# One Householder step on VectorE: h from beta and alpha, and the next column made ahead of the scaled pair

**Trace summary.** The page is one execution under the profiler, slowest core; times in us unless marked ns, Lnnn a source line. Parts: engine busy times, 40 slices in busy tenths (PEclk is TensorE's granted clock), DMA queues, the critical chain, the costliest instruction groups (busy, mean ns, idle before and its releaser), DMA issues. The chain is left out here.

```text
span 702.1 us, 14603 instructions; the slowest of 8 cores (698.7 to 702.1 us)
## 1 busy us (share of the span) xinstructions
PE 621.7 (89%) x4037; PEld 484.3 (69%) x4045; DVE 613.5 (87%) x3496; ACT 486.6 (69%) x1561; POOL 158.4 (23%) x528
## 2 busy tenths in 40 slices
PE   6999999999999999999938979868866878979996
PEld 4777888888898999999714434333345675757986
DVE  4999999999999999999899979997888878566776
ACT  0135888899998999898546857975935436686563
POOL 2434333333333333333240000000022640000000
PEclk9999999999999999999958988986988999999997
DMA  0792000000000000000000000000020000310001
GB/s 17 190 281 62 1 2 1 2 2 2 1 3 1 2 1 2 1 2 2 2 0 0 1 1 1 1 0 1 0 106 15 2 1 13 49 61 0 1 1 60
DMA packets 11279, 15.75 MB, mean 22 GB/s; under 512 B 2301, under 2 KB 6078, under 8 KB 10942
## 3 DMA queue, kind: packets, MB, share of 16 engines
q1 hardware_dynamic: 11198, 14.83, 7.7%
HBM read 12.73 MB, written 2.10 MB: 21 GB/s over the span
## 5 line engine op out<-in xcount | busy, mean ns | idle before, releaser
L131 PE MATMUL eig_pQ<-IAQ 128*128 128x256 bf16 x685 | 125.0, 272 | 0.3 <-PEq L149 0.3
L677 PE MATMUL eig_pD<-big,L_W 128*128 128x256 f32 (+1 forms) x306 | 90.9, 379 | 0.0
L131 PEld LDWEIGHTS eig_pQ<-IAQ 128*128 128x128 bf16 x685 | 79.4, 121 | 8.2 <-issue 0.5
L605 ACT ACTIVATE eig_mu<-eig_pS,tiny 128x1 f32<-128x1 f32 x126 | 32.9, 261 | 75.0 <-PE eig_pS L736 72.0
L941 DVE SCALAR_TENSOR_TENSOR eig_prod<-eig_shifts,eig_d,eig_R 128x64 f32<-128x64 f32 x256 | 61.3, 280 | 0.3
L948 DVE SCALAR_TENSOR_TENSOR eig_R<-eig_R,eig_ne,eig_prod 128x64 f32<-128x64 f32 x256 | 60.9, 280 | 0.1
L755 PE MATMUL eig_pP<-IAQ,eig_X 128*128 128x256 f32 (+62 forms) x252 | 57.0, 307 | 0.4
L507 POOL TENSOR_SCALAR eig_wxm<-eig_X,eig_gm,eig_floor 128x1 f32<-128x1 f32 x126 | 47.0, 373 | 34.3 <-DVE eig_X L360 31.1
L539 ACT ACTIVATE eig_hb<-x,eig_b_b,eig_b_r 128x128 f32<-128x128 f32 x128 | 52.4, 485 | 0.0
L1777 PE MATMUL ls_gates<-split,Wih_hi 128*128 128x256 f32 (+2 forms) x168 | 44.2, 339 | 8.6 <-ACT x L1876 4.7
L528 ACT ACTIVATE eig_R<-x,eig_b_nm 128x128 f32<-128x128 f32 x128 | 49.5, 392 | 0.0
(11 more groups left out here) (540 smaller groups left out, 1849.7 us busy)
## 6 DMA issues: line engine op xcount, KB each, us to landing
x<-in_Wih SPq DMA_DIRECT2D x1, 1024.0 KB, 6.4
x<-in_Whh SPq DMA_DIRECT2D x1, 1024.0 KB, 8.3
rest<-x SPq DMA_DIRECT2D x16, 64.0 KB, 2.4
x<-rest SPq DMA_DIRECT2D x1, 1024.0 KB, 5.7
out<-x SPq DMA_DIRECT2D x4, 256.0 KB, 2.5
L_W<-in_L_W SPq DMA_DIRECT2D x2, 128.0 KB
srow_i<-in_srow_i SPq DMA_DIRECT2D x1, 128.0 KB
x<-in_x SPq DMA_DIRECT2D x8, 0.5 KB, 10.8
```

Of the source, the lines that this page charges most:

```text
L131: nc.tensor.matmul(bank[:, 0:FILL], bits[:, 0:P], bits[:, 0:FILL], start=True, stop=True)
L677: last = nc.tensor.matmul(pD[j][:, first * P:(first + count) * P], T["L0_W1"][:, j * P:(j + 1) * P], big[:, bass.ds(of_pair(k, l) + first ...
```

**Old kernel.**

| what | value |
|---|---|
| time, median of 3 runs (lowest, highest) | 705.34 us (704.11, 705.49) |
| the profiled execution: its own time | 703.97 us |
| the same execution: span on the slowest core | 702.1 us |
| spans of the eight cores | 698.7 to 702.1 us |
| busy over the span: PE, DVE, ACT, POOL | 621.7, 613.5, 486.6, 158.4 us |
| reflection steps: first and last start of line 355, of 126 | 16.4 and 346.2 us |
| the stretch 60 to 120 us: PE, DVE, ACT, POOL busy | 59.71, 57.65, 48.68, 22.75 us |
| granted TensorE clock in that stretch | 1.00 |

**Computes.**

```python
def _L2_gnn_ref(features, A, W1, b1, W2, b2):
    deg = jnp.sum(A, axis=0) + jnp.sum(A, axis=1) - jnp.diagonal(A)
    d_inv_sqrt = jnp.where(deg > 0, jax.lax.rsqrt(deg), 0.0)
    L_norm = d_inv_sqrt[:, None] * (jnp.diag(deg) - A) * d_inv_sqrt[None, :]
    _, U = jnp.linalg.eigh(L_norm)
    agg = jnp.einsum('mn,bnd->bmd', U.T, features)
    h = jax.nn.relu(agg @ W1 + b1)
    return jnp.einsum('nm,bmd->bnd', U, h @ W2 + b2)
...
x = x + _L0_gnn_ref(...); x = x + _L1_gnn_ref(...); x = x + _L2_gnn_ref(...); x = x + _L3_gnn_ref(...)
```

**Modification.**

`half_alpha` = sg x alpha is no longer made; `h` is made from `beta` (= mu2 x sg) and `alpha`, where it was made from `mu2` and `half_alpha`. Some waits on VectorE's own results are drawn tighter (`sync()` for `sync(1)`), one falls away. The next column `X3[:, n + 1, 0:1]` now comes directly behind `xh`, and the scaled pair `scaled_` (that is `utcol` and `tau_au`) comes behind it, with a wait on `u_ready`.

```diff
@@ -237,8 +237,8 @@
-    mu, rmu, mu2, sg, half_alpha, beta, h, s_, dot, wcol, gm, xh, wxm, along_q = (
-        sb(n, [P, 1]) for n in ("mu", "rmu", "mu2", "sg", "half_alpha", "beta", "h", "along", "dot", "wcol", "gm", "xh", "wxm", "q"))
+    mu, rmu, mu2, sg, beta, h, s_, dot, wcol, gm, xh, wxm, along_q = (
+        sb(n, [P, 1]) for n in ("mu", "rmu", "mu2", "sg", "beta", "h", "along", "dot", "wcol", "gm", "xh", "wxm", "q"))
@@ -358,13 +358,10 @@
                 link.mark(nc.vector.scalar_tensor_tensor(mu2[:, :], rmu[:, :], sigma, mu[:, :], ALU.mult, ALU.add))
                 v.wait_ge(wx_ready, n + 1)
                 nc.vector.scalar_tensor_tensor(wx, X3[:, n, 2:3], from_wcol, from_half, ALU.mult, ALU.subtract).then_inc(wx_kept, 1)
-                link.sync(1)
-                link.mark(nc.vector.tensor_tensor(half_alpha[:, :], sg[:, :], alpha, ALU.mult))
-                link.sync(1)
+                link.sync()
                 link.mark(nc.vector.tensor_tensor(beta[:, :], mu2[:, :], sg[:, :], ALU.mult))
-                link.sync(1)
-                link.mark(nc.vector.scalar_tensor_tensor(h[:, :], mu2[:, :], half_alpha[:, :], sigma, ALU.mult, ALU.add))
-                link.sync(1)
+                link.sync()
+                link.mark(nc.vector.scalar_tensor_tensor(h[:, :], beta[:, :], alpha, sigma, ALU.mult, ALU.add))
                 nc.vector.scalar_tensor_tensor(X3[:, n + 1, 2:4], IAQ[:, n + 1:n + 2 + P:P], beta[:, :], X3[:, n, 0:4:3], ALU.mult, ALU.add).then_inc(u_ready, 1)
                 link.sync()
                 link.mark(nc.vector.reciprocal(hinv, h[:, :]))
@@ -373,10 +370,11 @@
                 v.wait_ge(below_made, gm_of(n))
                 link.sync(1)
                 link.mark(nc.vector.scalar_tensor_tensor(xh[:, :], xm, hinv, gm[:, :], ALU.mult, ALU.mult))
+                v.wait_ge(below_made, wxm_of(n))
+                link.sync()
+                nc.vector.scalar_tensor_tensor(X3[:, n + 1, 0:1], xh[:, :], s_[:, :], wxm[:, :], ALU.mult, ALU.subtract).then_inc(x_ready, 1)
+                v.wait_ge(u_ready, n + 1)
                 link.mark(nc.vector.tensor_tensor(scaled_[:, :], X3[:, n + 1, 2:4], hinv.broadcast_to([P, 2]), ALU.mult))
-                v.wait_ge(below_made, wxm_of(n))
-                link.sync(1)
-                nc.vector.scalar_tensor_tensor(X3[:, n + 1, 0:1], xh[:, :], s_[:, :], wxm[:, :], ALU.mult, ALU.subtract).then_inc(x_ready, 1)
                 background(turn, r, "d")
```

**Estimate beforehand.** The prediction took the reflection steps to be bound by one chain running almost wholly through VectorE's own results. A net 0.095 us over 126 steps made 12 us, and 705.3 + 12 gave about 717 us, range 708 to 724.

**Outcome.** The changed kernel takes 722.15 us (median of three runs, 722.01 to 724.74) against 705.34 us before. It is 16.8 us slower. Ratios, and the times of the experiments, leave out executions in a slower state into which any of these kernels can fall (with the old order put back two took 719.8 and 730.1 us, the others 705 to 706 us).

What follows compares the result with a forecast made beforehand.

Steps and rivals of the forecast that it cites:

- Removing half_alpha saves next to nothing: Reflection step, VectorE: beta takes half_alpha's place, h waits about 0.18 us for it; h, u, reciprocal stay to about 0.01 us.
- The swap lengthens the way from xh to q by 0.10 to 0.17 us: Tail of each step: q must wait 0.18 us for scaled, so xh to q goes from 0.46 to 0.56-0.63 us.
- the estimate that the column would start 0.25 to 0.32 us behind xh: Next column, now waiting for xh alone, starts 0.25 to 0.32 us behind it, at most 0.07 us earlier than before.
- Part of it is hidden in the wait for the root: Next step's wait for root mu: about 0.1 us of slack in the late step, little seen in middle steps.
- 0.095 us a step, 12 us in all, 717 us: Net growth of VectorE's chain taken over 126 steps, added to 705.3 us.
- The other side: Column 0.07 us earlier, mu sets most steps' pace: 0.05 us in 126 steps, 699 us; faster by over 0.2%: chance 0.08.

**Why the prediction was nearly right, and what was off.**

The main cause is the swap of the scaled pair and the next column. It makes VectorE's chain 0.124 us longer in each reflection step, 15.5 us of the 16.8 us: q reads the scaled pair and now stands right behind it. With the swap alone and the old way to h the kernel took 721.55 us, 1.0258 times the time before, the same as the whole change (1.0259); with the swap undone and the new way to h kept it took 705.79 us, ratio 1.0016.

- *Removing half_alpha saves next to nothing.* Right. Before, h waited 0.18 us for half_alpha, and beta was issued inside that wait; now beta stands in its place and h waits 0.18 us for beta. From the start of wx, the instruction ahead of this pair, to that of h it was 0.310 us and is 0.316 us. An instruction that fell away left the wait as long as it was.
- *The swap lengthens the way from xh to q by 0.10 to 0.17 us.* Right in kind, at the upper end in size: 0.511 us became 0.680 us, +0.169 us. The step that was off is the estimate that the column would start 0.25 to 0.32 us behind xh. It started 0.346 us behind it on average (median 0.32), where it had been 0.355 us with the scaled pair in between, so the column came practically no earlier. What held it at 0.32 us was the pair of waits in front of it, for xh and for the mask from GpSimd: with the second one moved in front of xh the distance fell to 0.25 us (whether the number of waits counts, or that this one is on another engine, is not shown). The mask itself was not late: in 95 of 126 steps it was done before xh started, and the column still came at 0.32 us. The kernel before had the same pair of waits and the same median of 0.32 us, so the scaled pair had stood in a gap that was there anyway.
- *Part of it is hidden in the wait for the root, so that 0.095 us is left of 0.10 to 0.17 us.* Right in kind, and more was hidden: 0.063 us, where the middle of that range less 0.095 makes 0.04. The reciprocal of the next step, which waits for the root, follows the update of A by 0.204 us where it had been 0.246; in the first 50 steps nothing changed there, in the last 25 it fell from 0.269 to 0.158 us. The rest was not foreseen: dot, which waits for TensorE, follows q by 0.080 us where it had been 0.101.
- *0.095 us a step, 12 us in all, 717 us.* The mis-sized term is this net: 0.169 less 0.063, plus about 0.02 us in small parts (most of it 0.015 us in front of s_, which waits for TensorE's products), is 0.124 us. That makes 15.5 us, and the whole came to 16.8 us. The range to 724 us held the median; one of the three executions, at 724.74 us, lay above it.
- *Slower TensorE clock on some cores.* Not foreseen. In the profiled execution, the slowest of the three, five of the eight cores ran some of the first steps at a granted clock of 0.50 (1.2 GHz). On the two slowest the first 25 steps took 3.22 us each, against 2.96 us on the three undisturbed cores; their last reflection started 6 us later, and the slowest core sets the time. The main cause does not need it: the three undisturbed cores alone are 16.7 to 18.5 us longer than before. Why the clock fell on some cores and not on others was not tried: just before, from 10 to 20 us, TensorE was busy 8.85 us on each of the five and 8.95 us on each of the three, and 9.4 us on core 6 before the change.
- *The other side: an earlier column lets the root set the pace.* It could not happen, since the column came practically no earlier (0.346 us behind xh for 0.355).

That q's wait for the scaled pair is a large part of the loss was tested by itself: with dot made between the two the changed kernel took 710.64 us, ratio 1.0086, and the mean step fell from 2.762 to 2.692 us, so 0.071 of the 0.124 us came back. Where the other 0.053 us lie is not shown by a run of its own.

**What to carry to other kernels.**

In a chain of small instructions on one engine, look at which instruction fills the time in which a result is on its way: moving it out to "free" the next one leaves the gap as it is, and puts the moved one's own arrival time into the chain. Before reordering, write down for each reader how far its source stands ahead of it; here a short product's result can be read 0.18 to 0.19 us behind its start. One independent instruction of 0.22 us in between, such as dot, covered that time (q then started 0.13 us behind dot, without a wait), while beta alone, 0.07 us behind half_alpha, did not cover it for h. Count the waits in front of a critical instruction as well: here two of them, one on another engine, held it 0.07 us longer than one on VectorE's own result.

**What the runs showed of the hardware.**

VectorE's SCALAR_TENSOR_TENSOR instructions on 128x1 columns last 0.21 to 0.22 us, but the next instruction starts 0.13 to 0.14 us behind one of them when it need not wait for it. A product of two columns (TENSOR_TENSOR, 0.15 us) is followed after 0.06 to 0.08 us by an independent instruction and after 0.18 to 0.19 us by one that waits for it; behind a SCALAR_TENSOR_TENSOR (0.22 us) the waiting one starts after 0.25 us, as the column does behind xh when it has that wait alone.

The Trainium skill, on the page "VectorE: DVE Perf Modes", section "The DRAIN you can't avoid", says that an operation that is not held starts before the pipeline of the one before is empty. This case's trace agrees: without a wait on the one before, the scaled pair starts 0.14 us behind the column, which lasts 0.22 us. The same section of the Trainium skill says, from a chain of eight copies, that the semaphore after each costs nothing extra. For the small instructions here the trace differs: a wait on a product just issued makes 0.18 to 0.19 us out of 0.06 to 0.08. For them the measurement decides.

A pair of waits, one on another engine and one on VectorE's own result, held the column until 0.32 us behind xh, also in the 95 of 126 steps in which GpSimd's mask was done before xh started; with the one wait on VectorE's own result it started after 0.25 us.
